# Causal and class-masked attention on eight cores: the distance between a step's scores and its values goes from two steps to one

## The diff under test

`LAG` goes from 2 to 1. In the list of events the values of a step then stand after the scores of the next step, where they stood after the scores of the step after that; the copy of a unit's result and its transpose move with them. In the model of the search the index of the values that ScalarE's ring of four waits for moves by one, since one more product with the values has been placed by then. The search runs anew and returns a list of its own. The instructions on the engines stay the same in kind and number.

```diff
-LAG = 2
+LAG = 1
 PRING = 4
...
-            done = pace.on_scalar(max(made, pace.values[-2] + DRAIN if a == 0 and s >= PRING else 0.0),
+            done = pace.on_scalar(max(made, pace.values[-3] + DRAIN if a == 0 and s >= PRING else 0.0),
                                   wide / 1200 + 0.053)
```

## What the kernel has to compute

```python
def _shaped_attention(x, W_attn, alpha, beta, gamma):
    ...
    scores = jnp.einsum('bhqd,bhkd->bhqk', q, k) * hd ** (-0.5)
    scores = jnp.where(tril, scores, -jnp.inf)
    att = jax.nn.softmax(scores, axis=-1)
    ...
    shaped = beta * att + alpha * Id[None, None] - gamma * MC[None, None]
    y = jnp.einsum('bhqk,bhkd->bhqd', shaped, v)
def _L0_ffn_ref(x, g_info, W_qkv, W_proj, b_proj):
    ...
    sim = (qg_n[None, None] * q_n).sum(-1).mean(-1)
    sim = (sim - sim.min()) / (sim.max() - sim.min())
    pos = sim > 0.9
    logits = jnp.einsum('bqhd,bkhd->bhqk', q * scale, k)
    def masked_attn(tok_mask):
        key_mask = jnp.concatenate([jnp.ones((Bx, REG), bool), tok_mask], axis=1)
        l = jnp.where(key_mask[:, None, None, :], logits, -jnp.inf)
        a = jax.nn.softmax(l, axis=-1)
        return jnp.einsum('bhqk,bkhd->bqhd', a, v)
    ...
    return out @ W_proj + b_proj
x = x + _L0_attn_ref(layernorm(x), ...) + _L0_ffn_ref(layernorm(x), ...)
```

## Where the time went without the edit

| | |
|---|---|
| three runs, us | 751.49, 771.83, 857.61 |
| median, us | 771.83 |
| the profiled execution's own time, us | 749.93 |
| its span on the slowest core, us | 747.8 |
| spans of the eight cores, us | 742.8 to 747.8 |
| granted TensorE clock | 1.0 on seven cores, 0.998 on one |

### One profiled run, no edit

The page is one execution under the profiler, slowest core; times in us unless marked ns, Lnnn a source line. Parts: engine busy times, 40 slices in busy tenths (PEclk is TensorE's granted clock), DMA queues, the critical chain, the costliest instruction groups (busy, mean ns, idle before and its releaser), DMA issues.

```text
span 747.8 us, 15475 instructions; the slowest of 8 cores (742.8 to 747.8 us)
## 1 busy us (share of the span) xinstructions
PE 715.9 (96%) x6400; PEld 248.4 (33%) x6400; DVE 607.0 (81%) x1136; ACT 476.8 (64%) x609; POOL 86.8 (12%) x85
## 2 busy tenths in 40 slices
PE   6999999899899999999999999999999999999997
PEld 3365433344324334333332232222322232222333
DVE  3863078788989999999999999999999999999022
ACT  2363323454787677676767767767777767778873
POOL 4252105586000000000000000000000000000000
PEclk9999999999999999999999999999999999999999
DMA  8865876445702404206007000320000000000001
GB/s 200 273 213 107 174 127 113 107 118 148 145 2 43 87 1 90 47 2 135 2 1 134 2 2 1 71 64 1 2 2 2 1 1 3 2 1 1 3 22 35
DMA packets 26653, 46.47 MB, mean 62 GB/s; under 512 B 6008, under 2 KB 16768, under 8 KB 26456
## 3 DMA queue, kind: packets, MB, share of 16 engines
q1 hardware_dynamic: 26072, 43.92, 25.6%
q0 software_dynamic: 512, 1.57, 1.4%
HBM read 32.48 MB, written 10.51 MB: 57 GB/s over the span
## 4 chain that ended last, share of the span: by engine, by line
PE 76%; DVE 11%; ACT 3%; issue 1%; ACTq 0%; DVEq 0%
PE att_o_ps L1387 23%; PE att_score L1353 20%; PE att_slot L1285 15%; DVE att_part_max L1582 8%; PE att_score L618 4%; PE att_score L635 4%; ACT prob L1498 3%; PE att_score L612 2%; PE att_slot L1446 1%; PE att_slot L1436 1%; PE att_score L1338 1%; PE att_o_ps L1381 1%; PE att_slot L1295 1%; PE att_o_ps L172 0%; PE att_score L184 0%
## 5 line engine op out<-in xcount | busy, mean ns | idle before, releaser
L1582 DVE TENSOR_REDUCE att_part_max<-att_slot 128x1 f32<-128x512 f32 (+1 forms) x832 | 504.3, 662 | 50.7 <-PE att_slot L1295 25.6
L1498 ACT ACTIVATE prob<-att_score 128x1024 f32<-128x1024 f32 (+1 forms) x452 | 395.5, 929 | 145.4 <-PE att_score L1353 118.3
L1353 PE MATMUL att_score<-ops_qt,ops_kt 60*128 60x512 bf16 (+7 forms) x1792 | 221.5, 355 | 2.9 <-ACT prob L1498 1.0
L1285 PE MATMUL att_slot<-ops_kt,ops_qt 58*128 58x512 bf16 (+1 forms) x832 | 158.3, 377 | 14.9 <-DVE att_part_max L1582 14.0
L1387 PE MATMUL att_o_ps<-prob,v_f 128*17 128x512 f32 x1024 | 135.0, 598 | 0.0
L1285 PEld LDWEIGHTS att_slot<-ops_kt,ops_qt 58*128 58x128 bf16 x832 | 39.9, 93 | 223.8 <-DVE att_part_max L1582 215.7
L1353 PEld LDWEIGHTS att_score<-ops_qt,ops_kt 60*128 60x128 bf16 (+1 forms) x1792 | 76.4, 95 | 91.3 <-ACT prob L1498 37.8
L1387 PE MATMUL att_o_ps<-prob,v_a 128*17 128x512 f32 (+3 forms) x768 | 80.6, 491 | 0.0
L342 PE MATMUL cls_bank<-ops_kt,w_p 128*128 128x512 f32 x64 | 30.3, 628 | 2.5 <-DMA ops_kt<-in_x_t 1.6
L618 PE MATMUL att_score<-ops_kt,w_p 128*128 128x512 f32 x64 | 31.4, 616 | 0.0
L690 POOL TENSOR_TENSOR prob<-prob 128x512 bf16<-128x512 f32 x24 | 28.2, 1176 | 22.3 <-ACT prob L685 22.3
(11 more groups left out here) (161 smaller groups left out, 434.1 us busy)
## 6 DMA issues: line engine op xcount, KB each, us to landing
ops_kt<-in_x_t SPq DMA_DIRECT2D x16, 512.0 KB, 12.1
k_parts<-prob SPq DMA_DIRECT2D x32, 192.0 KB, 2.8
ops_kt<-k_parts SPq DMA_DIRECT2D x16, 384.0 KB, 7.7
ops_kt<-k_parts SPq DMA_DIRECT2D x16, 256.0 KB
q_parts<-prob SPq DMA_DIRECT2D x16, 192.0 KB, 2.8
ops_qt<-q_parts SPq DMA_DIRECT2D x16, 192.0 KB, 8.5
prob<-in_x_own SPq DMA_DIRECT2D x1, 2048.0 KB, 17.2
ops_kt<-k_parts SPq DMA_DIRECT2D x16, 128.0 KB
```

Of the source, the lines that this page charges most:

```text
L1285: mm = nc.tensor.matmul(slots[:, (k + par) % SLOTS, 0:w], qt[n % BUFS][rows, 2 * a, q0:q0 + P], kt[n % BUFS][rows, 2 * a, kb * QB:kb * QB ...
L1353: mm = nc.tensor.matmul(pair[:, par, lo:QB], kt[n % BUFS][rows, 2 * a + part, j * P:(j + 1) * P], qt[n % BUFS][rows, 2 * a + part, i * QB ...
L1498: nc.scalar.activation(prob[:, s % PRING, heads, lo:QB], score[:, banks, lo:QB], ACT.Exp, scale=SCALE).then_inc(exp_done, 1)
L1582: nc.vector.tensor_reduce(maxima[:, par, a, t, kb:kb + 1], slots[:, (k + par) % SLOTS, 0:w], AX.X, ALU.max).then_inc(slot_used, 1)
```

## A guess before measuring

TensorE was taken to set the pace in attention, busy 488 of 500 us from 190 to 690 us. From 750 us, 0 plus 0 to 2 plus or minus 5 gave 750 us, 741 to 761 in 8 of 10 cases.

## Measured

The kernel now needs 0.51% more time.

| | before | after |
|---|---|---|
| median of the runs, us | 761.77 (8 runs) | 775.44 (8 runs) |
| executions that the ratio uses, us | 751.41, 751.49, 751.51, 751.70 | 754.16, 755.45 |
| ratio after to before | | 1.0051, 95% interval 1.0029 to 1.0074 |
| spans of the eight cores in the profiled execution, us | 742.8 to 747.8 | 745.0 to 753.3 |

Both medians contain executions in which cores of one die had a lower clock; the ratio leaves them out. The change made the kernel about 0.5% slower, some 3.8 us.

The account below looks back on a forecast made before the run.

Parts of the forecast that it names:

- values one step nearer to their scores wait for nothing new: Attention's steady flow: scores just ahead already wait for the same exponentials, so the new wait is about 0.
- the newly searched list: New merge of items: could lower or raise TensorE's 14.0 us of waits for row maxima by some 5 us.
- the 17 us that TensorE is idle: All TensorE idle time from 190 us on, some 17 us, set beside named waits of 14.0 and 1.0 us.
- The sum: Whole kernel: from 750 us, 0 plus 0 to 2 plus or minus 5 us; 750 us predicted.
- 0 in the steady flow: Attention's steady flow: the new wait of values for younger exponentials was put at about 0.
- 0 to 2 us at the ends of units and at the small units: Unit ends and small units with one exponential: perhaps 0.3 us at each of 20 units, some 2 us at most.
- 0.3 us for a younger exponential: Where a unit ends or the small unit has one exponential only: a new wait of perhaps 0.3 us each.
- the strongest way to the slow side: Worse merge: TensorE waits for row maxima more than twice as often, adding 16 us and more; kernel near 766 us.

## Review

### Why the prediction was wrong

**What happened.** The kernel became 0.5% slower (1.0051 of the time before, interval 1.0029 to 1.0074) because TensorE ran out of instructions in one dense block. Its program is brought in by packets of 16 KB, about 256 instructions each. The value products of the second small unit are 256 instructions that TensorE takes in 1.2 us, and with the new list of events the packet for the end of this block came too late. On seven of eight cores its transfer began 0.6 to 1.4 us after the block, and TensorE stood still for 1.9 to 2.6 us; on the other it began 0.7 us ahead of the block, and the pause was 0.6 us. On all eight, TensorE went on 2.3 to 2.7 us after the transfer's start. In the kernel before, the transfer began 1.3 to 1.9 us ahead of the block, and no wait is listed there. On six cores the granted clock was 0.50, the 1.2 GHz level, right after the pause.

Shown: 60 small matrix products in front of the attention, with the new distance and its list as they were, did away with the pause and the low clock behind it on all cores and with the whole loss (0.9998 of the time before, interval 0.9988 to 1.0008). And 120 such products in the kernel before, with its own order, brought pause and low clock to it and made it 1.0051 times as long, 0.9 us of which (0.0012) are the added products themselves. With 128 products in the changed kernel, 256 instructions or one whole packet, all eight cores stopped after the same 125 products of the block as without them; that run's time, at a granted clock of 0.83 to 0.87, can't be compared.

**What it cost.** From the second small unit's scores to the third's, the changed kernel without the pause takes 85.6 us on every core. With it the eight cores took 86.4 to 91.0 us, 89.4 in the mean, 3.8 us more. A pause of 2.1 us alone cost 2.3 us (87.9 us on the core that kept its clock); the low clock behind it cost another 1.5 us where the pause was the same (89.4), and some 3 us on a core with a pause of 2.2 us (90.9). The time of the kernel is that of its slowest core. Core 0 lost 5.0 us here (90.6), and another 1.7 us from the fourth small unit's scores to the end (55.3 us, 53.6 without the pause), where its clock fell a second time (0.76 in the mean from 743 to 750 us). The four slowest cores show this second fall, and take 55.3 to 55.5 us for that last stretch. The kernel before takes 54.1 to 54.6 us for it on its eight cores, the changed kernel without the pause 53.6 to 54.0, and what brings the second fall on isn't shown. The new order by itself costs nothing: from the first step's scores to the end, core 0 takes 559.4 us with it and without the pause, 560.1 in the kernel before.

**The right steps.** The prediction said that values one step nearer to their scores wait for nothing new, as the scores ahead of them already wait for the same exponentials. The changed kernel shows it: two exponentials end at 694.16 us (692.22 plus 1.94), and the values that read them start at 694.75.

```profile
692.22 1.94 ACT L1498 ACTIVATE prob<-att_score 128x1024 f32<-128x1024 f32 x2 [0.54 <-PE att_score L1353]
...
693.77 1.05 PE L1353 MATMUL att_score<-ops_qt,ops_kt 60*128 60x512 bf16 x8
...
694.75 1.05 PE L1387 MATMUL att_o_ps<-prob,v_f 128*17 128x512 f32 x8
```

All waits of these value products for exponentials come to 0.4 us. It also said that the newly searched list moves the waits for row maxima by no more than some 5 us either way: they went from 14.0 to 14.3 us over the span. One reading in it was off, without bearing on the outcome: it set the 14.0 us against the 17 us that TensorE is idle from 190 us on, but only 8.5 us of them lie there (8.7 after the change).

**The step that failed.** The sum took the change as a swap that adds and removes no instruction, and priced only waits between engines: 0 in the steady flow, 0 to 2 us at the ends of units and at the small units. It had no term for the supply of TensorE's own instructions, so it put that at nothing, and gave the small unit 0.3 us for a younger exponential. On seven of eight cores the late packet at one small unit cost 2.3 to 5.4 us (87.9 to 91.0, less 85.6). The forecast of 750 us, within 2%, held for what engines wait for each other; the result was slower by more than its uncertainty, and the strongest way to the slow side that was named, twice the waits for row maxima, wasn't what happened.

**The range.** 741 to 761 us contains the two times of the changed kernel that the ratio rests on (754.16 and 755.45 us) but not the median of all its runs, 775.44 us. The range was built on 750 us, although the median before already stood at 771.83.

**Packets and clock.** The Trainium skill, page "Runtime: NRT & Kernel Launch", section "Instruction fetch mechanics", says that an engine's program is brought in by a queue of its own in blocks of 16 KiB, 256 instructions, and that crossing such a boundary is mostly hidden. The trace agrees on the size (50 packets of 16 KB for 12,800 products and weight loads). Hidden it was at this block of the kernel before; in the changed one a single boundary stopped TensorE for 1.9 to 2.6 us on seven cores, and the measurement decides. The Trainium skill, page "TensorE: Matmul & The Clock Gate", Part 1, gives the clock a state at 1.2 GHz and one at 2.4 GHz; here the granted clock is 1.00 ahead of the pause and, on six cores, 0.50 behind it.

**Still open.** What decides when the packet's transfer begins isn't settled. With 8 products in front, the changed kernel's block of value products stands in the program where the unchanged kernel's stands, by the count of products and loads, and the same kinds of work precede it. Yet the transfer began 1.8 us ahead of the block in the unchanged kernel and 0.7 us after its start in the other (core 0). Nor do the runs show why the same pause of 2.1 us leaves the clock alone on one core and halves it on two others.

### What to carry to other kernels

A wait that no engine releases ("issue") in the middle of a dense run of short instructions is a reason to look at the instruction queue's transfers. Where a kernel has a block of some 256 instructions that run in about a microsecond, a change of order, or instructions added far ahead, can put it where its packet comes too late, as both did here; a difference of half a per cent between two orders is then no verdict on the orders. Unused products in idle gaps far ahead tell the two apart, and can take the loss back: 60 did here, 8 didn't.

### What the hardware showed that was not expected

One late packet of 16 KB cost more than its pause: TensorE stood for 1.9 to 2.6 us on seven of eight cores, and on six the granted clock was 0.50 afterwards, so that on one of them eight score products took 1.89 us where they took 1.04. The same program paused for 0.6 us on one core and for 2.6 us on another of the same execution, because the transfer began 0.7 us ahead of the block on the one and 1.4 us after its start on the other. The time from the transfer's start until TensorE went on stayed within 2.3 to 2.7 us, in all 32 pauses: on eight cores of the changed kernel, with 8 and with 128 products in front of it, and with 120 in front of the kernel before. The stop keeps its place in the program: 16 instructions more in front moved it from after product 125 of the block to after product 117.
